# Layer 1 of a four-layer graph network: gathers and additions of GpSimd one by one instead of eight and eight

## What was changed

In the 192 groups of the loop, each gather of the group ahead is followed by one addition of this group, and all waits that opened the gathers or the additions now stand at the head of the group. The first four gathers and two groups of additions, and the last two groups of additions, stay as they were.

```diff
+                def gather_and_add(ahead, m, h):
+                    pool.wait_ge(idx1_ready, ahead + 1)
+                    pool.wait_ge(merged_out, m + 1)
+                    pool.wait_ge(add_idx_ready, m + 1)
+                    for u in range(K1):
+                        pool.wait_ge(added[u], m * (16 * U1 // K1))
+                        pool.sem_inc(pool_go, 1)
+                    pool.sem_inc(added_free, 1)
+                    for u in range(U1):
+                        pool.indirect_dma_start(
+                            out=rows_s[:, h, u * H:(u + 1) * H], out_offset=None, in_=table_s,
+                            in_offset=bass.IndirectOffsetOnAxis(ap=idx1[:, h, u:u + 1], axis=0),
+                        ).then_inc(rows1_in[h], 16)
+                        if u >= K1:
+                            pool.wait_ge(added[u - K1], m * (16 * U1 // K1) + 16)
+                            pool.sem_inc(pool_go, 1)
+                        pool.indirect_dma_start(
+                            out=by_src[u % K1], out_offset=bass.IndirectOffsetOnAxis(ap=add_idx[:, h, u:u + 1], axis=0),
+                            in_=merged[:, h, u * H:(u + 1) * H], in_offset=None, compute_op=ALU.add,
+                            bounds_check=NPAD - 1, oob_is_err=False,
+                        ).then_inc(added[u % K1], 16)
                 with pool.Fori(0, TURNS1 - 2) as i:
                     for h in range(2):
-                        gather(i * 2 + (h + 4), h)
-                        add(i * 2 + (h + 2), h)
+                        gather_and_add(i * 2 + (h + 4), i * 2 + (h + 2), h)
```

## The computation

```python
edge_input = jnp.concatenate([x[row], x[col]], axis=1)
t_emb = jax.nn.silu(t[:, None] * Wt + bt)
h = jax.nn.silu(edge_input @ W1 + t_emb + b1)          # 128 hidden features an edge
edge_output = h @ W2 + b2
update = jnp.concatenate([edge_output[:, :d], edge_output[:, d:]], axis=0)
idx = jnp.concatenate([row, col], axis=0)
out = jax.ops.segment_sum(update, idx, num_segments=n)
```

## Baseline

| what | value |
|---|---|
| time, median of 3 runs | 24924.99 us (24920.88 to 24926.54) |
| the profiled execution's own time | 24898.43 us |
| its span | 24896.6 us |
| GpSimd (POOL) busy | 18456.2 us, 74% of the span |
| VectorE (DVE) busy | 8993.4 us, 36% |
| TensorE (PE) busy | 2039.5 us, 8% |
| ScalarE (ACT) busy | 929.9 us, 4% |
| POOL busy from 10000 to 11000 us (layer 1) | 808.30 us |
| DVE busy in the same stretch | 609.09 us |

### One profiled run, no edit

How to read it: one execution, slowest core, us unless ns; L and a number is a source line. 1 busy time by engine, 2 the same in 40 slices (tenths; PEclk the granted TensorE clock), 3 DMA queues, 4 the chain that set the end, 5 groups by cost and what they waited for, 6 DMA issues and landing times. The chain is left out here.

```text
span 24896.6 us, 149884 instructions
## 1 busy us (share of the span) xinstructions
PE 2039.5 (8%) x9830; PEld 1634.6 (7%) x9830; DVE 8993.4 (36%) x32533; ACT 929.9 (4%) x1379; POOL 18456.2 (74%) x18343
## 2 busy tenths in 40 slices
PE   2002000000100021111111200100010010001001
PEld 2001000000100021111111200000010010001001
DVE  5333222222222356666666422222233323332333
ACT  0000000000000011111111000000000000000000
POOL 4777777777777778888888677777767767776775
PEclk9999999999999965555555555555555555555555
DMA  1111222222222144444444311111111111111111
GB/s 48 53 52 54 78 79 78 71 78 79 64 66 65 58 109 103 105 103 104 103 104 103 102 53 52 51 51 53 53 48 52 53 46 52 53 52 46 53 52 42
DMA packets 1126900, 1691.88 MB, mean 68 GB/s; under 512 B 388249, under 2 KB 607267, under 8 KB 1126672
## 3 DMA queue, kind: packets, MB, share of 16 engines
q0 software_dynamic: 763520, 710.75, 15.2%
q1 hardware_dynamic: 363328, 980.63, 10.5%
HBM read 842.35 MB, written 850.64 MB: 68 GB/s over the span
## 5 line engine op out<-in xcount | busy, mean ns | idle before, releaser
L469 POOL DMA_INDIRECT rows<-table,idx x14112 | 13345.4, 946 | 4884.9 <-issue 4657.1
L1192 DVE SCALAR_TENSOR_TENSOR rows<-rows,mask_g 128x64 f32<-128x64 f32 x14112 | 4018.6, 285 | 9231.5 <-DMA rows<-table,idx 7700.2
L524 POOL DMA_INDIRECT by_src<-big,add_idx x1568 | 2513.0, 1603 | 493.6 <-issue 471.8
L504 POOL DMA_INDIRECT rows<-table_s,idx x1568 | 1512.1, 964 | 478.4 <-issue 452.6
L1188 DVE TENSOR_TENSOR rows<-rows,edge_w 128x448 f32<-128x448 f32 (+1 forms) x1344 | 527.2, 392 | 3147.8 <-DMA rows<-table,idx 3123.1
L667 PE MATMUL ps_last<-rows,chain 128*128 128x64 f32 x18 | 6.2, 446 | 15922.2 <-DVEq L1205 15922.2
L493 POOL DMA_INDIRECT agg<-partial,nidx x882 | 862.1, 977 | 288.8 <-issue 245.5
L780 PE MATMUL ps_main<-big,own 128*128 128x128 f32 x3136 | 726.7, 426 | 4252.4 <-ACT big L920 4252.4
L667 PEld LDWEIGHTS ps_last<-rows,chain 128*128 128x128 f32 x18 | 4.5, 313 | 15923.7 <-DVEq L1205 15923.7
L780 PEld LDWEIGHTS ps_main<-big,own 128*128 128x128 f32 x3136 | 678.9, 328 | 4300.2 <-issue 4300.2
L834 ACT COPY carry_rows<-ps_last 128x64 f32<-128x64 f32 x9 | 1.9, 212 | 17926.3 <-PE ps_last L667 17926.3
(11 more groups left out here) (186 smaller groups left out, 4629.2 us busy)
## 6 DMA issues: line engine op xcount, KB each, us to landing
partial<-rows SPq DMA_DIRECT2D x1008, 448.0 KB, 2.7
rows<-table,idx POOLq DMA_INDIRECT x14112, 2.4
fill_t<-zeros SPq DMA_DIRECT2D x224, 448.0 KB, 3.7
big<-sorted_src_row SPq DMA_DIRECT2D x196, 512.0 KB
big<-fill_t SPq DMA_DIRECT2D x196, 512.0 KB
partial<-own SPq DMA_DIRECT2D x196, 512.0 KB, 2.8
table<-own SPq DMA_DIRECT2D x126, 224.0 KB, 1.9
by_src<-zeros SPq DMA_DIRECT2D x56, 448.0 KB, 3.7
```

The costliest lines, as they stand in the source:

```text
L469: pool.indirect_dma_start(out=rows[:, s, u * F:(u + 1) * F], out_offset=None, in_=table, in_offset=bass.IndirectOffsetOnAxis(ap=idx[:, s, ...
L504: pool.indirect_dma_start(out=rows_s[:, h, u * H:(u + 1) * H], out_offset=None, in_=table_s, in_offset=bass.IndirectOffsetOnAxis(ap=idx1[: ...
L524: pool.indirect_dma_start(out=by_src[u % K1], out_offset=bass.IndirectOffsetOnAxis(ap=add_idx[:, h, u:u + 1], axis=0), in_=merged[:, h, u ...
L1192: step.up(nc.vector.scalar_tensor_tensor(rows[:, s, u * F:(u + 1) * F], before, mask_g[:, s, u:u + 1], rows[:, s, u * F:(u + 1) * F], ALU. ...
```

## Expected

GpSimd was taken to bound layer 1, at 25.4 us a group. A loss of 5.8 us a group, 1114 us over 192 groups, plus 0.3 us a group for later landing led to 26100 us, range 25750 to 26450.

## Timing with the edit

Slower: a run takes 5.3% more time than it did.

The changed kernel takes 26233.89 us (median of 4 runs, 26233.19 to 26234.61) against 24922.94 us (median of 4) for the kernel before on the same chip: a ratio of 1.0526, 95% interval 1.0513 to 1.054, or 1311 us more. Divided by the 192 groups that the change touches, that is 6.83 us a group. GpSimd's busy time hardly grew (18456.2 us before, 18572.7 us after); its share of the span fell from 74% to 71%.

What follows compares the result with a forecast made beforehand.

Steps and rivals of the forecast that it cites:

- GpSimd bounds layer 1, and the change takes no work from it: Layer 1 on GpSimd: eight gathers and eight additions with their issue, 25.4 us a group, stay as they were.
- The rival by which they would fall to a gather's length: GpSimd's additions between gathers would drop to 0.96 us, 983 us off, about 24000 us; chance of faster 0.04.
- The chain from last gather to next step: Head of each step: 8.0 us from last gather's end to next gather, 2.2 us filled, 5.8 us lost a group.
- the landing: First part of that 8.0 us: the last gather's data arrive about 2.4 us after its end.
- Restart: Last part of that 8.0 us: GpSimd starts the next gather some 0.3 us after ScalarE's second copy.
- The middle: Part of that 8.0 us from VectorE's first sum to the end of ScalarE's second copy: 5.3 us.
- The cost of alternation itself: GpSimd's queue: a gather behind an addition may land a little later, 0.3 us a group.
- The sum: Whole loss over 192 groups: 1114 us of idle time plus 0.3 us a group for later landing, giving 26100 us.
- The wait for the previous additions: Head of each step: 3.4 us from the last addition's end to the index calculation, hidden in the longer chain.

## Afterwards

### Why the prediction was right about the loss, and which terms were off

The main cause is the wait for the merged rows, which the change put at the head of each step. ScalarE copies the merged rows of one group only after the hidden values of the next group, and these need all eight of that group's gathers. In the new order only one addition lies between the last of those gathers and the wait. GpSimd therefore stood idle for 6.45 us at the head of a typical step (6.64 us on average), against 0.30 us before, and a step takes 32.25 us instead of 25.43 us: 6.82 us x 192 = 1309 us, of 1311 us measured. When ScalarE alone was reordered, so that it copied the merged rows before it turned to the next group, the idle time fell to 2.69 us and the time to 25493.97 us, 740 us of the loss undone with GpSimd's program as changed. With four gathers ahead of the waits, and gathers and additions in turn behind them, the kernel took 25087.73 us, so that 1146 of the 1311 us were gone.

Point by point:

- **GpSimd bounds layer 1, and the change takes no work from it.** Held, as far as work goes: GpSimd's busy time grew by 116.5 us only. Additions take 1.593 us on average now and took 1.602 us before, so their length did not come from standing eight in a row. The rival by which they would fall to a gather's length, with a time of about 24000 us, is refuted.
- **The chain from last gather to next step was put at 8.0 us; it is 8.33 us in a typical step and 8.5 us on average.** The path was right, two of its terms were not. For the landing I took 2.4 us from the gather's end, but that median counts from issue, and it is that of other layers' gathers, of 64 values a row and not 128: VectorE starts 1.74 us after the gather's record has ended. Restart was put at 0.3 us and is 1.31 us (from ScalarE's last copy, at 10240.83, to the gather at 10242.14). The middle, 5.3 us over VectorE and ScalarE, came out at 10240.83 - 10235.55 = 5.28 us. The errors of the two terms, -0.66 and +1.01 us, cancel in large part, which was luck.
- **The cost of alternation itself was put at 0.3 us a group, as a later landing.** As far as two runs price it, the size was about right; the place was not. The gather's own record became longer, 1.036 us against 0.964 us, which is 0.58 us a group in the changed kernel. But part of that comes without alternation: with eight gathers and eight additions as before and only the waits moved to the head, gathers took 0.999 us, 0.28 us a group. Between that kernel and the one that goes in turn with ScalarE reordered, in both of which the landing of an addition ends the wait at the head, lie 65 us, or 0.34 us a group, and their gathers differ by as much: 8 x (1.042 - 0.999) = 0.34 us. A later landing does not show: gathers land 2.6 us after their issue (medians) in the changed kernel and in that with eight and eight.
- **The sum.** The terms gave 1114 + 58 = 1172 us, and the forecast lies 1175 us above the kernel before. Measured are 192 x 6.34 = 1217 us of idle time ahead of gathers and 192 x 0.58 = 111 us of longer gathers, less 192 x 0.10 = 19 us of shorter additions, 1309 us in all. Of the 137 us that the terms fell short, 103 us are thus idle time, since the chain was longer than put, and the rest is the gathers less the additions.
- **The wait for the previous additions hides in the chain.** Held in the changed kernel, but it is large once bared: put at 3.4 us, it left 2.70 us idle. With the waits at the head and eight gathers and eight additions as before, the kernel took 25428.89 us, 508 us above the kernel before, with some 2.70 us idle at each head. The three runs split the loss thus: 508 us for waiting at the head for landed additions; 25493.97 - 25428.89 = 65 us for going in turn; 26233.89 - 25493.97 = 740 us for the merged rows on top. Split in another order, the parts would differ, since the two waits overlap.

That the record of a gather ends before its data are there agrees with the Trainium skill, "Perfetto Trace Analysis", section "Summary: the profiler window per engine type": for a transfer that GpSimd issues, the recorded window ends once the descriptors are made, and the movement of the data is not in it. The trace agrees, 1.74 us between the end of the gather's record and VectorE's start.

The Trainium skill, "DMA: Bandwidth & Descriptors", section "Anatomy of one DMA — SWDGE (gpsimd) path", gives about 2.0 us fixed plus bytes / 436e3 for a transfer on GpSimd's path; for the 64 KB of one gather (128 rows of 128 f32 values) an estimate by this page is 2.15 us. The trace has 2.6 us for these gathers and 3.4 us for the additions, and the measurement decides.

### What to carry to other kernels

When two streams are woven into one, the order of the instructions can be the smaller part of the change: every wait that guarded one stream now guards both from where it stands. Ask of each wait what its last producer is and how much work lies between that producer's issue and the wait; here going in turn cost 1311 us with the waits at the head, 1005 us with one gather ahead of them, and 167 us with four, where half of the pairs still go in turn. And a wait that hides behind a longer one comes out when the longer one is cured, so reckon it before promising the whole of a gain.

### What was not expected of the hardware

- After a wait, GpSimd's restart is not the 0.30 us that stand between two of its transfers: from the end of the last copy that the gather needed to the gather's start it took 1.31 us, and from the landing of the addition that the gather needed some 0.9 us. VectorE, released by the same queue processor at the head, started 0.60 us before that gather. In 30 of 191 heads of the changed kernel GpSimd was idle for over 1 us more than in the others; why is open.
- A gather becomes longer when it stands between additions, 1.036 us against 0.964 us on average, and the additions do not become shorter to match (1.593 against 1.602 us). In the kernel before, the one gather of a step that stands right behind an addition already took 1.01 us on average over the 192 steps, and the seven behind a gather 0.96 us. What makes it longer was not tried.
- An addition does not always land 3.4 us after its issue. With four gathers ahead of the waits, the last addition of a step took some 7 us in every second step and some 5 us in the others (medians), and where it took 7 us the next step's first addition was held up by it. Why was not tried.
